# An expert's bias put into PSUM by a copy instead of a matmul, from step 18 on

**Profile.** How to read it: one execution, slowest core, us unless ns; L and a number is a source line. 1 busy time by engine, 2 the same in 40 slices (tenths; PEclk the granted TensorE clock), 3 DMA queues, 4 the chain that set the end, 5 groups by cost and what they waited for, 6 DMA issues and landing times.

```text
span 198.4 us, 4222 instructions
## 1 busy us (share of the span) xinstructions
PE 182.9 (92%) x1051; PEld 156.3 (79%) x1051; DVE 145.6 (73%) x450; ACT 82.5 (42%) x217; POOL 91.6 (46%) x103
## 2 busy tenths in 40 slices
PE   7979999999988999999999999999999999999800
PEld 5538777788876879999999999989999999996600
DVE  0599998979977579888865775696555555559994
ACT  2265773605013366666654333343333333433000
POOL 0142334000028777787867877775333333335100
PEclk9999999999999999999999999999999999999855
DMA  5990112857604799999823544443322322766466
GB/s 208 376 376 1 58 53 96 195 106 160 135 2 119 235 276 354 302 289 294 264 95 108 159 137 128 137 137 106 134 97 96 108 101 85 239 191 203 140 212 213
DMA packets 21786, 33.34 MB, mean 168 GB/s; under 512 B 3616, under 2 KB 16808, under 8 KB 21675
## 3 DMA queue, kind: packets, MB, share of 16 engines
q1 hardware_dynamic: 16531, 22.69, 37.6%
q0 software_dynamic: 3792, 8.40, 13.4%
q10 hardware_dynamic: 1440, 1.98, 2.8%
HBM read 20.72 MB, written 8.26 MB: 146 GB/s over the span
## 4 chain that ended last, share of the span: by engine, by line
PE 76%; DVE 14%; DMA 5%; issue 3%; SPq 0%; DVEq 0%; ACT 0%; POOLq 0%
PE bank L1211 23%; PE bank L1232 19%; PE bank L1086 8%; PE bank L1196 5%; PE bank L1221 5%; PE bank L1110 4%; PE bank L1203 4%; DMA blocks<-xr 3%; DVE x L898 2%; PE bank L1159 2%; PE bank L1075 2%; DVE stats L590 2%; PE bank L1050 2%; DMA blocks<-rows,fetch_i 2%; PE bank L1128 2%
## 5 line engine op out<-in xcount | busy, mean ns | idle before, releaser
L399 POOL DMA_INDIRECT results<-spare,goal_i x47 | 47.8, 1016 | 36.9 <-DVE spare L860 30.5
L392 POOL DMA_INDIRECT blocks<-rows,fetch_i x32 | 33.3, 1040 | 33.1 <-DVE fetch_i L777 23.7
L1232 PE MATMUL bank<-arena,spare 88*128 x188 | 48.5, 381 | 0.0
L1211 PE MATMUL bank<-split,xg_hi 128*128 x188 | 45.4, 323 | 0.0
L1232 PEld LDWEIGHTS bank<-arena,spare 88*128 88x128 f32 x188 | 31.9, 189 | 3.0 <-issue 0.4
L1211 PEld LDWEIGHTS bank<-split,xg_hi 128*128 128x128 f32 x188 | 32.8, 188 | 0.5 <-issue 0.2
L1211 PE MATMUL bank<-split,xg_lo 128*128 x94 | 30.3, 322 | 0.0
L851 DVE TENSOR_TENSOR spare<-bank,spare 128x176 f32<-128x176 f32 x47 | 16.0, 340 | 19.2 <-ACT spare L544 18.6
L544 ACT ACTIVATE spare<-bank 128x176 f32<-128x176 f32 x47 | 14.9, 317 | 34.5 <-PE bank L1211 33.7
L539 ACT CAST xg_hi<-bank 128x256 fp32r<-128x256 f32 x47 | 17.5, 372 | 27.8 <-PE bank L1196 27.1
L860 DVE COPY spare<-bank 128x256 f32<-128x256 f32 x47 | 19.8, 422 | 10.7 <-PE bank L1232 10.5
(11 more groups left out here) (169 smaller groups left out, 248.9 us busy)
## 6 DMA issues: line engine op xcount, KB each, us to landing
xg<-blocks SPq DMA_DIRECT2D x46, 128.0 KB
spare<-w_in SPq DMA_DIRECT2D x16, 352.0 KB, 4.7
arena<-w_in SPq DMA_DIRECT2D x1, 2816.0 KB
split<-results SPq DMA_DIRECT2D x16, 128.0 KB, 2.8
spare<-wpack SPq DMA_DIRECT2D x3, 385.0 KB, 7.6
blocks<-xr SPq DMA_DIRECT2D x4, 256.0 KB, 6.6
rows<-blocks SPq DMA_DIRECT2D x4, 256.0 KB, 2.3
spare<-results SPq DMA_DIRECT2D x8, 128.0 KB
```

Of the source, the lines that this page charges most:

```text
L392: pool.indirect_dma_start(out=blocks[:, t % BRING, :], out_offset=None, in_=rows[:, :], in_offset=bass.IndirectOffsetOnAxis(ap=fetch_i[:, ...
L399: pool.indirect_dma_start(out=results[:, :], out_offset=bass.IndirectOffsetOnAxis(ap=goal_i[:, j:j + 1], axis=0), in_=result[:, slot, :], ...
L1211: ins = pe.matmul(dst, a[:, par, half, :], split[:, bass.ds(e, 1), w, cols].rearrange("p a n -> p (a n)"), start=False, stop=half == KD - ...
L1232: ins = pe.matmul(dst, e_ht[:, par, half, :], w2[:, bass.ds(e, 1), half, :].rearrange("p a n -> p (a n)"), start=half == 0, stop=half == 1)
```

**Old kernel.**

- time, median of 3 runs: 200.75 us (200.64 to 201.33)
- the profiled execution's own time: 200.19 us
- its span in the trace: 198.4 us
- TensorE matmul busy: 182.9 us (92%)
- VectorE busy: 145.6 us (73%)
- ScalarE busy: 82.5 us (42%)
- GpSimd busy: 91.6 us (46%)
- moved by DMA: 33.34 MB

**Computes.**

```python
scores = softmax(x @ gate_w.T)
weights, indices = top_k(scores, 4)
for each expert e:
    h = silu(x @ w1[e].T + b1[e]) * (x @ w3[e].T + b3[e])
    y += dense_w[:, e, None] * (h @ w2[e].T + b2[e])
```

**Change tried.** For steps 18 to 46 the matmul that spreads the bias is left out. SyncE loads the expert's row of 352 biases from DRAM into all 128 partitions (four buffers), ScalarE copies it into the step's PSUM bank, and the six matmuls accumulate onto it. VectorE no longer builds the one-hot matrix for these steps. SyncE reads its run-time numbers four at a time. The bias buffers lie where the first rank's results were loaded; the results of three ranks now all go over the weights of finished experts, and the third rank's load waits for step 44's up-projection.

```diff
-        picked = [spare[:, 3 * T + SC * PACK:3 * T + SC * PACK + TT * D]]
-        done_experts = split[:, 0:EARLY_RANKS].rearrange("p e a n -> p (e a n)").bitcast(F32)
-        picked += [done_experts[:, n * TT * D:(n + 1) * TT * D] for n in range(EARLY_RANKS - 1)]
+        bias = spare[:, 3 * T + SC * PACK:3 * T + SC * PACK + BIASES * 2 * INTER].rearrange("p (n i) -> p n i", n=BIASES)
+        done_experts = split[:, 0:5].rearrange("p e a n -> p (e a n)").bitcast(F32)
+        picked = [done_experts[:, n * TT * D:(n + 1) * TT * D] for n in range(EARLY_RANKS)]
...
+            def values_at(table, first, last, top):
+                numbers = nc.values_load_multi_w_load_instructions(table, engines=(mybir.EngineType.SP,), min_val=0,
+                                                                   max_val=top)[1]
+                return dict(zip(range(first, last), numbers))
...
             def load_tile(j, slot):
-                home = sp.value_load(plan[0:1, 1, j:j + 1], min_val=0, max_val=BRING - 1)
+                if j % GROUPED == 1:
+                    last = min(j + GROUPED, TILES)
+                    homes.update(values_at(plan[0:1, 1, j:last], j, last, BRING - 1))
+                home = homes.pop(j)
...
+            def load_bias(j):
+                if (j - BY_COPY) % GROUPED == 0:
+                    last = min(j + GROUPED, TILES)
+                    owner.update(values_at(plan[0:1, 0, j:last], j, last, E - 1))
+                e = owner.pop(j)
+                if j == BY_COPY:
+                    sp.wait_ge(t_w_lo, E)
+                at_least(sp, t_bias, j - BY_COPY - BIASES + 1)
+                sp.dma_start(bias[:, j % BIASES, :], bias_in[bass.ds(e, 1), :].broadcast_to((P, 2 * INTER))
+                             ).then_inc(bias_here[j % BIASES], 16)
...
+                if BY_COPY <= j + RING < TILES:
+                    load_bias(j + RING)
...
-            sp.wait_ge(t_up, (TT + 1) * EARLY_RANKS)
+            sp.wait_ge(t_up, (TT + 1) * 3)
             for r in range(EARLY_RANKS):
+                if r == 2:
+                    sp.wait_ge(t_up, (TT + 1) * 5)
...
+            def preset(j, par):
+                act.wait_ge(bias_here[j % BIASES], 16 * ((j - BY_COPY) // BIASES + 1))
+                act.wait_ge(t_h, j - 1)
+                act.copy(bank[:, UP + par, 0:2 * INTER], bias[:, j % BIASES, :]).then_inc(t_bias, 1)
...
                 if j + 3 < E:
                     high_weights(j + 3)
+                if BY_COPY <= j + 2 < TILES:
+                    preset(j + 2, par)
                 copy_h(j, par)
...
+                if j + 2 < BY_COPY:
+                    set_spread(j + 2, (slot + 2) % RING)
                 if j + 2 < TILES:
-                    set_spread(j + 2, (slot + 2) % RING)
                     low_x(j + 2, par)
...
             def up_tile(j, slot, par):
-                pe.wait_ge(spread_set, j + 1)
-                at_least(pe, t_h, j - 1)
                 dst = bank[:, UP + par, 0:2 * INTER]
-                pe.matmul(dst, spread[:, slot, :], btab[:, :], start=True, stop=False)
+                if j < BY_COPY:
+                    pe.wait_ge(spread_set, j + 1)
+                    at_least(pe, t_h, j - 1)
+                    pe.matmul(dst, spread[:, slot, :], btab[:, :], start=True, stop=False)
+                else:
+                    pe.wait_ge(t_bias, j - BY_COPY + 1)
```

**Estimate beforehand.** TensorE was taken to bound steps 18 to 46. Saving 29 x 0.16 = 4.6 us from 200.75 gave 196.1, and with a little for small waits 196.3 us, range 195.0 to 198.6.

**Effect.** The edit cost 5.0% of the run time.

The changed kernel is slower: 212.02 us (median of 4 runs, 209.96 to 213.76) against 201.04 us for the kernel before in the same comparison, a ratio of 1.0495 with a 95% interval of 1.0445 to 1.0544, which leaves one disturbed run out. The profiled execution took 212.19 us, its span is 210.3 us.

The account below looks back on a forecast made before the run.

Parts of the forecast that it names:

- The side of the forecast: Whole kernel: faster, at 196.3 us; chances faster 0.84, same 0.08, slower 0.08.
- SyncE's grouped reads are off the path: SyncE, steps 18 to 46: its grouped reads were said to be off the path; no size was given.
- The room for the copy: ScalarE, between SiLU and up-projection: bias copy of 0.37 to 0.51 us fits in 0.70 us, about 0.2 us to spare.
- The matmul's worth: TensorE, steps 18 to 46: one bias matmul less per step saves 0.16 us, 29 x 0.16 = 4.6 us.
- The traffic: DMA engines: bias rows of 180 KB per step, 78 GB/s, about the 83 GB/s carried now, ordered four steps ahead.
- The tail: Behind the last step, set by VectorE: moves forward whole, and should not wait for the third rank's later load.
- The other side: Copy or its bias row 0.2 us late every step, stalling TensorE: 5.8 us, ending at 202 us; slower 0.08.

**Why the prediction was wrong.**

The main cause of the loss is SyncE's own time for reading run-time numbers: the change has it read each step's expert besides the place of its x block, and it then falls behind and orders x too late. With nothing changed but that the bias row's number was fixed in the program (some rows were another expert's), so that SyncE did not read the experts, while an order of x and one of a bias row still took 1.28 us together, the ratio to the kernel before went from 1.0495 to 1.0011, a difference of 4.84% or 9.7 us, with as many rows and bytes loaded.

- **The side of the forecast.** It said 196.3 us, a gain; measured were 212.02. The step that failed is the sentence that SyncE's grouped reads are off the path. No time of SyncE's was added up. In the trace after, a grouped read of four numbers takes about 2.1 us (1.97 to 2.33), as much as four single ones (2.2 us); two such reads per four steps and two orders of 0.64 us per step make 2.3 us per step, as much as TensorE's 2.27 us, before three more reads of 2.2 to 2.9 us for the ranks and the waits for gathers, GpSimd's transfers of x's sorted rows into on-chip memory. From its first order of x at 98.3 us to its last bias row at 180.6 us SyncE spends 29 x 1.28 + 15 x 2.1 + 7.6 = 76 us at work and 6 us in waits for gathers and for the last weights, of 82 us. TensorE's weight loads waited 10.4 us for x, in the kernel with the fixed numbers 4.1 us. After the longest of these waits TensorE's granted clock stood at 0.50 from 168 to 170 us, which made that step about 1.3 us longer again.
- **That grouping would relieve SyncE.** The forecast did not price it. With the grouped reads alone put into the kernel before, the ratio was 1.0015 (0.9990 to 1.0041).
- **The room for the copy.** It was estimated at 0.37 to 0.51 us, with about 0.2 us to spare; the copy took 0.458 us (mean of 29) and 0.35 us were left in the step looked at. This held.
- **The matmul's worth.** 0.16 us per step, 4.6 us in all, were claimed. With the bias rows loaded for four steps only, so that SyncE has next to nothing more to do, the kernel gained 3.3 us (ratio 0.9837). Single steps reach 2.27 us, but ten took 2.34 on average instead of 2.43: in three of them the turn of h and the down-projection together take about 0.2 us longer. In those three TensorE's own read of an expert's number, which stands ahead of them, took 0.42 to 0.50 us, in the other seven 0.30 to 0.32. That this read delays them, and no longer hides behind a step that is one matmul shorter, is argued from their order, and no run tested it.
- **The traffic.** The forecast put the rows at nothing, because their 78 GB/s are about what the DMA engines carried before at 26% busy and they are ordered four steps ahead. With 16 of 352 elements loaded per bias row the ratio was 1.0331 instead of 1.0495, so the bytes cost some 3.3 us. With the rows loaded for four steps only x landed in 2.0 us (median), with all of them, but without the reads of the experts, in 3.8 us, and the ratio rose from 0.9837 to 1.0011: the rows' orders and bytes together cost 1.74%, 3.5 us.
- **The tail.** It was said to move forward whole. In the trace after, SyncE orders the load of the first rank's results only when its loop over the steps is through (last bias row at 180.6 us), at 181.2 us instead of 167.0. VectorE's first addition waits for them, the product of the last step stands behind it, and TensorE waits 2.4 us for that. The last up-projection was 9.4 us later than before (its last matmul with x's low part started at 188.2 instead of 178.8); with these 2.4 us it makes up the 11.9 us by which the span grew, but for 0.1.
- **The other side.** The strongest way to a slower kernel was to be a late copy or bias row, which would end at 202 us. ScalarE waited only 3.8 us for bias rows from 100 to 190 us; what stalled TensorE was x, for which its weight loads waited 10.4 us.

The sum, in parts of the time before, from the differences between the kernels named above: -1.6% from TensorE's step, +1.7% from the rows' orders and bytes, +4.8% from the reads, +4.9% in all, each ratio being uncertain by 0.3 to 0.5%. The parts are taken in this order, and in another they would come out differently: SyncE's lateness and slow landings add up on the same wait.

**What to carry to other kernels.**

When work is moved to another engine, add up the time of the engine that feeds it, orders and register reads with their gaps, against the new, shorter step, although the profile does not count it as busy. Here a step of 2.43 us left SyncE 2.43 - 1.2 = 1.2 us beside one order and one read; the change took 0.64 + 2.1 / 4 = 1.2 of it and shortened a step in which nothing waits by 0.16, and one in-order queue served both the urgent rows of x and the patient rows of bias. The Trainium skill, in "Trainium Kernel Development and Optimization", section "Key Constraints", says that orders from several engines' queues run on the same 16 DMA engines, and that issuing from several saves just the sequencer's issue time. The trace agrees as far as the shared engines go: the gathers, which GpSimd orders, took 4.1 us (median, 98 to 172 us) to land in the changed kernel, and 3.3 us with SyncE's bias rows loaded for four steps only, as in the kernel before. No run here gave the orders of the bias rows to another queue.

**What was not expected of the hardware.**

- Four numbers read by one instruction and unpacked took SyncE 1.97 to 2.33 us in the steps looked at, four read singly 2.2 us in the shortest case: the load itself was 0.9 to 1.35 us long for four and 0.27 for one, and each number's unpacking took 0.15 us and a gap of about 0.1 in either form.
- Another 176 KB per step nearly doubled the landing time of 128 KB of x, from 2.0 to 3.8 us, at a DMA share of 52 to 76% instead of 30 to 54% (windows from 100 to 170 us).
